# RWKV time mix: state products and score-by-value products as one stage on four 64x64 tiles, decay projection on 64x64 tiles, another order

### What does this kernel compute?

```python
def _wkv(r, k, v, w, u):
    def step(state, inp):
        rt, kt, vt, wt = inp
        kv = kt[..., :, None] * vt[..., None, :]
        out = jnp.einsum('bhk,bhkv->bhv', rt, state + u[None, :, :, None] * kv)
        return (state * wt[..., None] + kv, out)
    ...
w = jnp.tanh(wx @ p['td_w1']) @ p['td_w2']
w = jnp.exp(-jnp.exp(p['time_decay'][None, :, None, :] + w.reshape(b, t, H, HS).transpose(0, 2, 1, 3)))
out = _wkv(r4, k4, v4, w, p['time_first']).transpose(0, 2, 1, 3).reshape(b * t, H, HS)
mu = out.mean(-1, keepdims=True)
var = ((out - mu) ** 2).mean(-1, keepdims=True)
out = ((out - mu) / jnp.sqrt(var + EPS)).reshape(b * t, d) * p['gn_w'] + p['gn_b']
return out.reshape(b, t, d) * g @ p['Wo']
```

### What does the change do?

- `st.0`, `ov.0` and `st.1` become one TensorE stage `so`. Before, the state products of one half used one row half of the array and both column halves, and the score-by-value products used the two tiles on the diagonal. Now each state product of one half of the rows is issued beside a score-by-value product of the other half of the rows, on the other column half, so that the four 64x64 tiles take turns.
- For that, the outputs of the odd heads are written with the two token halves of 64 swapped (`swapped`), in `ov` (the products with the state) too. The swap is taken back where ScalarE copies the transposed outputs (`yt`): in place of two activations on 128 partitions there are six on 64 partitions, one of them over 256 columns and two over 128 for each of the two column blocks.
- The second state result no longer uses bank C again; it takes a turn on the shared banks (use `t`). The wait of `ov.1` for `ov.0` is a wait for the whole stage `so`.
- The decay projection `pw2` computes 64 output channels at a time, on four 64x64 tiles, with twice as many matmuls of the same 128 columns.
- `ORDER` is another for all four engines. TensorE's and ScalarE's parts are lists over the same other stages; the cut at which a step begins lies elsewhere.

Lines that only rename a wait, and the order of the other three engines, are left out.

```diff
--- before.py
+++ after.py
@@ -24,25 +24,25 @@
 
 PE, DVE, AC, POOL = "PE", "DVE", "ACT", "POOL"
 ORDER = {
-    PE: """1/2 pv; 4/4 ht.1; 1/2 lev.2; 4/4 dn; 2/1 turn.cm; 1/2 lev.3 pg lev.4; 0/0 turn.tm; 2/1 ck.0 ck.1; 1/2 lev.5; 2/1
-        ck.2; 0/0 mix; 1/2 lev.6; 2/1 cr; 1/2 kt; 0/0 mf.0 mf.1 mf.3; 1/2 st.0 ov.0 ov.1 st.1; 2/1 cv; 0/0 pw1 pk; 1/2 yt;
-        0/0 pr; 4/3 xt; 0/0 mf.4 mf.2; 1/2 wo; 0/0 pw2; 4/3 gu.0.0; 0/0 lev.1; 1/1 turn.tm; 0/0 pv lev.2; 3/2 turn.cm; 4/3
-        gu.0.1; 1/1 mix; 0/0 lev.3 pg; 3/2 ck.0; 0/0 lev.4; 1/1 mf.0 mf.1 mf.3; 0/0 lev.5; 3/2 ck.1 ck.2; 1/1 pw1; 0/0
-        lev.6; 1/1 pk; 0/0 kt; 3/2 cr; 1/1 pr; 4/3 ht.0; 1/1 mf.4 mf.2; 0/0 st.0 ov.0 ov.1 st.1; 4/3 gu.1.0 gu.1.1; 1/1 pw2;
-        0/0 yt; 3/2 cv; 1/1 lev.1; 0/0 wo""",
...
+    PE: """0/1 mf.1 mf.3; 1/3 ov; 2/2 cv; 0/1 pw1; 1/3 yt; 0/1 pk pr; 4/4 xt; 0/1 mf.4 mf.2; 1/3 wo; 0/1 pw2; 4/4 gu.0.0;
+        0/1 lev.1; 1/2 turn.tm; 0/1 pv lev.2; 4/4 gu.0.1; 1/2 mix; 0/1 lev.3; 3/3 turn.cm; 0/1 pg; 1/2 mf.0 mf.1 mf.3;
+        0/1 lev.4; 3/3 ck.0 ck.1; 1/2 pw1; 0/1 lev.5; 1/2 pk; 3/3 ck.2; 1/2 pr; 0/1 lev.6; 3/3 cr; 0/1 kt; 4/4 ht.0; 1/2
+        mf.4 mf.2; 0/1 so ov; 4/4 gu.1.0; 1/2 pw2; 4/4 gu.1.1; 0/1 yt; 3/3 cv; 0/1 wo; 1/2 lev.1; 4/4 ht.1; 1/2 pv
+        lev.2; 4/4 dn; 2/1 turn.cm; 1/2 lev.3 pg; 0/0 turn.tm; 1/2 lev.4; 2/1 ck.0 ck.1; 1/2 lev.5; 2/1 ck.2; 1/2 lev.6;
+        0/0 mix; 1/2 kt; 2/1 cr; 1/2 so; 0/0 mf.0""",
...
@@ -56,7 +56,7 @@
         between = {1: ("pv", l), 3: ("pg", l)}
         for j in range(1, LEVELS + 1):
             s += [("lev", (l, j))] + ([between[j]] if j in between else [])
-        s += [("kt", l), ("st", (l, 0)), ("ov", (l, 0)), ("ov", (l, 1)), ("st", (l, 1)), ("gna", l), ("gnb", l), ("yt", l), ("wo", l)]
+        s += [("kt", l), ("so", l), ("st", (l, 0)), ("ov", l), ("st", (l, 1)), ("gna", l), ("gnb", l), ("yt", l), ("wo", l)]
         streams.append(s)
     for l in range(L):
         s = [("lna", f"cm{l}"), ("lnb", f"cm{l}"), ("turn", f"cm{l}"), ("cmix", l)]
...
@@ -98,9 +98,9 @@
 MIX_PSUM = {("turn.tm", "x"): "B", ("mix", "m"): "C", ("mf.0", "m"): "A", ("mf.1", "m"): "B", ("mf.3", "m"): "C", ("pw1", "d"): "A",
             ("pk", "k"): "B", ("pr", "r"): "C", ("mf.4", "m"): "AB", ("mf.2", "m"): "C", ("pw2", "w"): "BC", ("lev.1", "a"): "AB",
             ("pv", "v"): "C", ("lev.2", "a"): "AB", ("lev.3", "a"): "AB", ("pg", "g"): "C", ("lev.4", "a"): "AB", ("lev.5", "a"): "AB",
-            ("lev.6", "a"): "AB", ("kt", "k"): "C", ("st.0", "s"): "C", ("ov.0", "o"): "AB", ("st.1", "s"): "C", ("yt", "y"): "C",
+            ("lev.6", "a"): "AB", ("kt", "k"): "C", ("so", "s"): "C", ("so", "o"): "AB", ("yt", "y"): "C",
             ("wo", "o"): "A"}
-SHARED_PSUM = [("turn.cm", "x"), ("ck.0", "k"), ("ck.1", "k"), ("ck.2", "k"), ("cr", "r"), ("cv", "v"), ("xt", "x"), ("dn", "o")]
+SHARED_PSUM = [("so", "t"), ("turn.cm", "x"), ("ck.0", "k"), ("ck.1", "k"), ("ck.2", "k"), ("cr", "r"), ("cv", "v"), ("xt", "x"), ("dn", "o")]
 SHARED_PSUM += [(f"gu.{c}.{u}", use) for c in range(2) for u in range(2) for use in "gu"] + [(f"ht.{c}", use) for c in range(2) for use in "ab"]
 
 
...
@@ -171,7 +171,7 @@
     uses, last = [0] * 8, [(k, 1) for k in range(8)]
     for b, kind, arg, _ in PLACES[PE]:
         for stage, use in SHARED_PSUM:
-            if b >= CHAN and stage == stage_name(kind, arg):
+            if stage == stage_name(kind, arg):
                 HOME[b, kind, arg, use] = (SHARED[len(HOME) % len(SHARED)],)
         for (stage, use), letters in MIX_PSUM.items():
             if b < CHAN and stage == stage_name(kind, arg):
...
@@ -723,15 +723,19 @@
                 act.activation(r, r, ACT.Square).then_inc(ev["relu2"][b], 1)
 
             def gna(i, b, l):
-                filled(act, i, b, "ov", (l, 0), "o")
-                act.activation(o_sq[b].rearrange("p (e n) -> p e n", e=HP), banks(b, "ov", (l, 0), "o")[:, :, 0:W // HP], ACT.Square)\
+                filled(act, i, b, "so", l, "o")
+                act.activation(o_sq[b].rearrange("p (e n) -> p e n", e=HP), banks(b, "so", l, "o")[:, :, 0:W // HP], ACT.Square)\
                     .then_inc(ev["gn_sq"][b], 1)
 
             def yt(i, b, l):
                 filled(act, i, b, "yt", l, "y")
+                lower, upper = slice(0, HS), slice(HS, P)
                 for k in range(KC):
-                    ins = act.activation(o_T[b][:, k, :], bank(b, "yt", l, "y")[:, k * TT:(k + 1) * TT], ACT.Identity,
-                                         bias=col("gn_b", l, k), scale=col("gn_w", l, k))
+                    w, shift, y = col("gn_w", l, k), col("gn_b", l, k), bank(b, "yt", l, "y")[:, k * TT:(k + 1) * TT]
+                    act.activation(o_T[b][lower, k, :], y[lower, :], ACT.Identity, bias=shift[lower, :], scale=w[lower, :])
+                    for q in range(2):
+                        to, of = (x[upper, :].rearrange("p (c q t) -> p c q t", c=NC, q=2) for x in (o_T[b][:, k, :], y))
+                        ins = act.activation(to[:, :, q, :], of[:, :, 1 - q, :], ACT.Identity, bias=shift[upper, :], scale=w[upper, :])
                 ins.then_inc(free_of(b, "yt", l, "y"), 1)
 
...
@@ -1169,9 +1174,9 @@
                 fill(pe, i, b, "pw2", l, "w")
                 emptied(pe, i, b, "pw1", l, "d")
                 for m in range(KC):
-                    for c in range(NC):
-                        p = slice(c * ED, (c + 1) * ED)
-                        ins = pe.matmul(bank(b, "pw2", l, "w", c)[:, m * P:(m + 1) * P], td_w2[p, l, m * P:(m + 1) * P], decay_h[b][p, :],
+                    for g, c in TILES:
+                        p, n = slice(c * ED, (c + 1) * ED), m * P + g * HS
+                        ins = pe.matmul(bank(b, "pw2", l, "w", c)[g * HS:(g + 1) * HS, m * P:(m + 1) * P], td_w2[p, l, n:n + HS], decay_h[b][p, :],
                                         start=True, stop=True)
                 ins.then_inc(full_of(b, "pw2", l, "w"), 1)
 
...
@@ -1213,50 +1219,52 @@
                         ins = pe.transpose(bank(b, "kt", l, "k")[:, c * D + k * P:c * D + (k + 1) * P], kk[b][:, k, c * P:(c + 1) * P], ident[:, :])
                 ins.then_inc(full_of(b, "kt", l, "k"), 1)
 
-            def st(i, b, lh):
-                l, half = lh
-                if half:
-                    fill(pe, i, b, "st", lh, "s")
-                else:
-                    emptied(pe, i, b, "kt", l, "k")
+            def so(i, b, l):
+
+                for use in "ost":
+                    fill(pe, i, b, "so", l, use)
+                emptied(pe, i, b, "kt", l, "k")
                 pe.sem_inc(pe_passed, 1)
-                t = slice(half * HH, (half + 1) * HH)
-                for c in range(NC):
-                    for h in range(H):
-                        k, p = head(h)
-                        s = slice(c * D + h * HS, c * D + (h + 1) * HS)
-                        ins = pe.matmul(bank(b, "st", lh, "s")[p, (k * NC + c) * HS:(k * NC + c + 1) * HS], ktok[b][t, s], vv[b][t, s],
-                                        start=True, stop=True)
-                ins.then_inc(full_of(b, "st", lh, "s"), 1)
-
-            def ov(i, b, lh):
-                l, half = lh
-                if not half:
-                    fill(pe, i, b, "ov", lh, "o")
-                    pe.sem_inc(pe_passed, 1)
+
+                def state(half, c, k, e):
+                    rows, n, s = slice(half * HH, (half + 1) * HH), (k * NC + c) * HS, c * D + (k * HP + e) * HS
+                    return pe.matmul(bank(b, "so", l, "st"[half])[e * HS:(e + 1) * HS, n:n + HS], ktok[b][rows, s:s + HS], vv[b][rows, s:s + HS],
+                                     start=True, stop=True)
+
+                def inside(q, c, k, e):
+                    rows, n, s = slice(q * HH, (q + 1) * HH), (c * KC + k) * HS, c * D + (k * HP + e) * HS
+                    return pe.matmul(bank(b, "so", l, "o", e)[swapped(e, q), n:n + HS], att[b][rows, e, c * KC + k, :], vv[b][rows, s:s + HS],
+                                     start=(c == 0 and k == 0), stop=False, skip_group_check=True)
+
+                for half in range(2):
                     for c in range(NC):
                         for k in range(KC):
                             for e in range(HP):
-                                for q in range(2):
-                                    p, n, s = slice(q * HH, (q + 1) * HH), (c * KC + k) * HS, c * D + (k * HP + e) * HS
-                                    ins = pe.matmul(bank(b, "ov", lh, "o", e)[p, n:n + HS], att[b][p, e, c * KC + k, :], vv[b][p, s:s + HS],
-                                                    start=(c == 0 and k == 0), stop=False, skip_group_check=True)
-                    ins.then_inc(ev["scores_out"][b], 1)
-                else:
-                    after(pe, i, "scores_out", b, "kt", l)
-                    emptied(pe, i, b, "st", (l, 0), "s")
-                    pe.sem_inc(pe_passed, 1)
-                    for c in range(NC):
-                        for k in range(KC):
```

(69 more changed lines are left out.)

### Where does the old version spend its time?

One profiled execution on the slowest core, in us unless ns is written; L12 is line 12 of the kernel. 1 busy time (PEld: TensorE's weight loads), 2 busy tenths in 40 slices (PEclk: granted clock), 3 DMA queues, 4 the chain that ended last, 5 costly groups with the idle time before them and its releaser, 6 DMA issues.

```text
span 3124.1 us, 79562 instructions
## 1 busy us (share of the span) xinstructions
PE 2915.5 (93%) x33341; PEld 2312.3 (74%) x33341; DVE 2422.1 (78%) x5345; ACT 1254.2 (40%) x2451; POOL 1358.7 (43%) x1456
## 2 busy tenths in 40 slices
PE   5688999999999999999999999999999999999985
PEld 3467777777877777787777778777777777777763
DVE  4656887888788788878878887887888788788664
ACT  1233344444444444444444444444444444444331
POOL 3344444444444444444444444444444444444320
PEclk8799999999999999999999999999999999999987
DMA  4000000000000000000000000000000000000000
GB/s 143 13 5 8 12 5 12 8 12 12 12 12 5 12 8 12 12 12 12 5 12 8 12 12 12 12 5 12 9 12 12 12 12 5 12 8 12 8 8 7
DMA packets 36314, 41.57 MB, mean 13 GB/s; under 512 B 2749, under 2 KB 34681, under 8 KB 35961
## 3 DMA queue, kind: packets, MB, share of 16 engines
q1 hardware_dynamic: 35696, 36.32, 3.7%
q10 hardware_dynamic: 264, 0.16, 0.0%
HBM read 28.08 MB, written 8.39 MB: 12 GB/s over the span
## 4 chain that ended last, share of the span: by engine, by line
PE 85%; DVE 9%; issue 3%; ACT 1%; POOL 1%; DMA 0%; ACTq 0%; DVEq 0%; POOLq 0%
PE ps_all L1088 11%; PE ps_all L1277 11%; PE ps_all L1291 11%; PE ps_all L1310 10%; PE ps_all L1096 10%; PE ps_all L1200 6%; PE ps_all L1329 5%; PE ps_all L1080 3%; PE ps_all L1127 3%; PE ps_all L1228 2%; PE ps_all L1242 2%; DVE sxrk L955 2%; PE ps_all L1112 2%; PE ps_all L1253 1%; PE ps_all L1174 1%
## 5 line engine op out<-in xcount | busy, mean ns | idle before, releaser
L581 POOL TENSOR_TENSOR mixin<-mixin,hT_tm 128x512 f32<-128x512 f32 x320 | 408.6, 1290 | 641.7 <-DVE mixin L921 639.8
L955 DVE TENSOR_TENSOR sxrk<-sxrk,dec 128x512 f32<-128x512 f32 x384 | 286.2, 745 | 146.8 <-PE ps_all L1200 135.7
L1277 PE MATMUL ps_all<-chan,cwk 128*128 128x256 f32 x1536 | 362.5, 386 | 3.9 <-DVE chan L906 3.1
L1291 PE MATMUL ps_all<-cwv,chan 128*128 128x256 f32 x1536 | 347.6, 383 | 0.0
L921 DVE SCALAR_TENSOR_TENSOR mixin<-ps_all,vcol,sxrk 128x256 f32<-128x256 f32 x640 | 270.4, 477 | 73.7 <-PE ps_all L1131 59.5
L1277 PEld LDWEIGHTS ps_all<-chan,cwk 128*128 128x128 f32 x1536 | 285.1, 191 | 48.7 <-issue 10.9
L1291 PEld LDWEIGHTS ps_all<-cwv,chan 128*128 128x128 f32 x1536 | 288.2, 191 | 40.0 <-DVE ffn_work L1016 0.5
L1200 PEld LDWEIGHTS ps_all<-sxrk 64*64 64x64 f32 x12288 | 219.1, 136 | 110.8 <-issue 110.8
L563 POOL TENSOR_TENSOR rstd<-var,powc 128x2 f32<-128x2 f32 x224 | 181.8, 811 | 246.8 <-DVE var L868 240.6
L1200 PE MATMUL ps_all<-sxrk 64*64 64x32 f32 x12288 | 256.3, 222 | 26.0 <-DVE att L962 26.0
L589 POOL TENSOR_TENSOR dec<-dec 128x256 f32<-128x256 f32 (+5 forms) x384 | 204.8, 533 | 32.4 <-ACT dec L716 7.3
(11 more groups left out here) (179 smaller groups left out, 6133.0 us busy)
## 6 DMA issues: line engine op xcount, KB each, us to landing
xin<-in_L_attn_x_dram SPq DMA_DIRECT2D x32, 256.0 KB, 2.7
tok<-in_L_attn_x_dram SPq DMA_DIRECT2D x32, 256.0 KB, 2.7
out_dram<-x SPq DMA_DIRECT2D x32, 256.0 KB, 2.1
cwk<-in_L_attn_cWk_dram SPq DMA_DIRECT2D x2, 768.0 KB, 8.2
cwv<-in_L_attn_cWv_dram SPq DMA_DIRECT2D x2, 768.0 KB, 10.1
ffn_work<-in_L_wmod_dram SPq DMA_DIRECT2D x2, 512.0 KB, 6.1
tok<-in_L_ffn_w_down_dram SPq DMA_DIRECT2D x1, 704.0 KB, 4.0
tok<-in_L_ffn_w_gate_dram SPq DMA_DIRECT2D x1, 640.0 KB, 8.1
```

The source lines that it names most:

```text
L581: pool.tensor_tensor(m, m, hT["tm", l][:, :, :, 1:P + 1].rearrange("p k c t -> p (k c) t"), ALU.add).then_inc(ev["mixed"][b], 1)
L955: v.tensor_tensor(rko, rko, t, ALU.mult).then_inc(ev["rk_lev"][b], 1)
L1277: ins = pe.matmul(bank(b, "ck", lj, "k")[:, m * TT:(m + 1) * TT], cwk[:, l, k, n:n + P], k_in[:, k, :], start=(k == 0), stop=(k == KC - 1))
L1291: ins = pe.matmul(bank(b, "cv", l, "v")[:, c * D:(c + 1) * D], relu[t // 2][:, t % 2, c * P:(c + 1) * P], cwv[:, l, t, :], start=(t == 0), ...
```

### How fast was the old version?

| | before |
|---|---|
| time, median of 3 runs | 3127.02 us (3124.57 to 3130.32) |
| span of the profiled execution | 3124.1 us |
| TensorE (PE) busy | 2915.5 us, 93% |
| TensorE weight loads (PEld) busy | 2312.3 us, 74% |
| VectorE (DVE) busy | 2422.1 us, 78% |
| GpSimd (POOL) busy | 1358.7 us, 43% |
| ScalarE (ACT) busy | 1254.2 us, 40% |
| chain that ended last, by engine | PE 85%, DVE 9%, issue 3%, ACT 1%, POOL 1% |
| mean granted TensorE clock | 0.974 |

### What was expected?

TensorE was taken to bound the kernel, so savings on its queue count almost one for one. A gain of 48 us less 5 us for copies and waits gave 3084 us, range 3062 to 3114.

### Did it help?

The kernel now needs 2.2% less time.

| | before | after |
|---|---|---|
| time, median of 4 runs each | 3126.69 us (3124.57 to 3130.32) | 3061.18 us (3057.65 to 3062.17) |
| ratio to before, 95% interval | | 0.9784 [0.977, 0.9798] |
| span of the profiled execution | 3124.1 us | 3058.3 us |
| TensorE busy | 2915.5 us | 2850.1 us |
| span less TensorE busy | 208.6 us | 208.2 us |

The account below looks back on a forecast made before the run.

Parts of the forecast that it names:

- the products take less of TensorE's queue: Steady part: TensorE is busy 976 us of a middle millisecond, so time off its queue shortens the program almost one for one.
- the size of the joint stage's saving: Joint stage, 64 passes: 1.24 to 1.38 us in place of 2.03, saving 42 to 51 us in all.
- The decay projection, 3 us: Decay projection, 0.65 us: four 64x64 tiles with twice the instructions save at most 0.1 us, about 3 us in all.
- ScalarE's copies, counted as 5 us of cost together with bank waits: Transposes' copies, 2.4 to 2.8 us in place of 1.1: output projection, state-add and shared-bank waits cost 5 us in all.
- The prediction's rival: Longer copies delay gating and projection 1 us a pass, borrowed bank holds TensorE 0.5: 96 us, about 3170; slower 0.08.

### Why was the prediction right on the direction and wrong on the size?

**Main cause, as predicted but larger: the products take less of TensorE's queue, because four 64x64 tiles work in turn.** The prediction said that TensorE bounds the kernel and that what the stage saves there comes off the time one for one. That held. TensorE's busy time went from 2915.5 to 2850.1 us, 65.4 less, the span from 3124.1 to 3058.3, 65.8 less, and TensorE's idle time stayed at 208 us. The state products, the scores by value and the products with the state took 2.87 us a pass before and take 1.94 us back to back (34 passes) or 1.09 + 0.63 us apart (30 passes): 66 us in all, of which 6 are shorter waits of TensorE for its own results (10.7 us before, 4.6 after). Inside the stages the matmul records started 30 ns apart before, two tiles at work, and start 15 ns apart now, four at work; back to back a pass is 0.93 us shorter for it, 59 us in 64 passes. The other 7 us come from the new order table: in 30 passes other products stand between the joint stage and the products with the state, so that TensorE does not wait there for its own results. With the new table and the old stages those 30 passes were shorter by the same amount (2.63 us in place of 2.87).

**The step that failed: the size of the joint stage's saving, 0.65 to 0.8 us a pass, 42 to 51 us in all.** It was 0.93 to 1.15 us a pass, 66 us. Both sides of the subtraction were misread, by about 10 us each. The old products were counted at 2.03 us, the sum of pieces of the chain without the gaps between them; the whole run of products from the first record to the next stage, less the 0.69 us of the products with the state, was 2.18. The new ones were counted as twice a 16-product stage of 0.62 to 0.69 us, 1.24 to 1.38. Each such stage has a fixed part: about 0.15 us pass from its last product's start to the next stage's, and doubling the products doubles only what comes before it. After the change four records start every 59 ns; 64 records are 0.94 us, and with 0.15 us at the end the stage is 1.09 us long. In the 34 passes in which the products with the state follow at once, a wait of 0.2 us fills this up again, to 1.25 us; in the other 30 it does not.

**What the issue order inside the stage is worth.** With the same joint stage issued in four groups of 16 records, each on two tiles, the kernel took 3088.0 us, 27 more. That is not the whole worth of the four tiles, for neighbouring groups use different tiles and overlap where they meet: records started 21 ns apart. No kernel was run in which the joint stage keeps strictly to two tiles; the 30 ns are those of the kernel before, and what the 27 us leave of the 59 rests on these rates. By the records, the first score-by-value product started after ten of sixteen state records that precede it in the program. The Trainium skill, page "TensorE: Matmul & The Clock Gate", section "The mechanism", says that matmuls start strictly in the order of the program and only weight loads are pulled ahead; the starts recorded in these traces differ from that, and the measurement decides.

**The decay projection, 3 us: right.** It went from 0.65 to 0.60 us in 64 passes.

**ScalarE's copies, counted as 5 us of cost together with bank waits: the length was right, the sign wrong in the new order.** They grew from 1.0 to 2.8 us a pass (1.1 to between 2.4 and 2.8 was estimated). With the two short copies put back in the changed kernel, the swap left out, it took 3091.1 us, 30 more. With these same unswapped copies cut into seven pieces, which end after 2.2 us, it took 3062.7. The late end is what helps: the gating on GpSimd that waits for the copies otherwise runs into VectorE's quantisation steps, one of 0.19 us then takes 1.21 and ends with the gating, one of 0.69 takes 1.61 on average, together 59 us of VectorE, and TensorE is idle for 237.7 us and not 208.2. The Trainium skill, page "SBUF — State Buffer", section "Who interferes with whom", says that a VectorE instruction in a mode with two ports, which a tensor-scalar operation can take, and a GpSimd instruction exclude each other, and that the one issued first keeps the shared ports to its end. The trace agrees: the 44-column clamp, started 0.10 us after the gating and held up by 1.02 us, ends within 0.04 us of it.

**The new order brings this collision, the long copies take it away.** The kernel before has short copies too, and there the clamp takes 0.19 us. With the new table and the old stages it takes 1.21 us in 29 of 64 places, and TensorE's idle time goes from 208.6 to 226.3 us. So the 30 us are no gain over the kernel before, but a loss avoided; that the idle time came out at 208 us again, and all else beside the stage near the 5 us that the prediction set against it, is two effects that cancel, and luck. In steps, the new table with the old stages took 3136.6 us, 7.5 more than the kernel before in the same series (3129.1; in the first series it took 3126.7). The joint stage and the decay projection in it, with short copies, took 3091.1, 45.5 less: TensorE is 56 us less busy and 11 us longer idle. The long copies took 30 off. The new table and long copies with the old stages were not run.

**The order table: a condition for the gain.** The prediction gave it no term. Alone it lost 7.5 us, with the collision in it. But with the joint stage in the order of before the kernel took 3468.8 us, 408 more than the changed one. The second state result borrows a shared bank, which shifts who takes turns with whom. The channel mix's value product then waits 6.5 us in each step for a copy that ScalarE makes late, and runs partly at the lower clock behind it (granted 0.95 in the middle of the run). With only that copy moved ahead, it took 3210.2. There the long copies cost as well: TensorE waited 21.5 us for a copy that stands right behind them. The prediction's rival had both, long copies on the path and a held bank, at 96 us of cost, but with the output projection and 0.5 us a pass in place of these stages. The new order keeps both off the path. How the last 149 us divide was not settled.

### What carries over to other kernels?

Size a longer or merged stage by its rate in the steady part plus one tail (here 59 ns for four records and 0.15 us), not by a multiple of a short stage's length, and take the old stage from its first record to the next stage's first, not by adding pieces. When a small stage moves on an engine with time to spare, look at which engine's work it releases and what that then meets: here 1.7 us more of ScalarE work a pass saved 30 us in the new order, because the GpSimd instruction behind it moved out of VectorE's way; in the order of before these two did not meet. When a variant issues the same work in another order, read the rate from its records before calling it the case without the effect. A borrowed buffer in a rotation changes the partner of every later user, so check who must empty each of them in the engines' orders.

### What did the runs show of the hardware that I had not expected?

- Matmuls on 64x64 tiles do not start strictly in the order of issue: a product for a free tile starts, by the records, ahead of up to six older records for busy tiles. Four records start every 59 ns on four tiles in turn, and two in the stages before the change.
- A VectorE clamp over 44 columns took 1.21 us in place of 0.19 beside a GpSimd product of 1.27 us, and a step over 512 columns 1.71 in place of 0.69; both happened only in the instructions that ran beside it.
- ScalarE's copies with scale and bias from PSUM hardly get shorter with fewer columns: 411 ns for 64, 470 for 128 and 556 for 256, on 128 partitions, so that cutting one into pieces is a cheap way to make it late, and a dear one otherwise.
